# Delta-rule layer: state answers on all four quarters of TensorE, with output weights in two orders, and the gated tokens turned ahead of the solve

## The edit

The outputs of answer_state and answer_new go to the half j ^ h of the PSUM partitions, not to h. For answer_state, whose operands lie on half h, this makes the four products of a head pair use four quarters of the array where they used two; answer_new used four and still does. For the second batch (j = 1) the two heads of a pair now lie in swapped halves. So the projection takes each batch by itself, with 64 stationary columns and its own half of the output partitions: the first with wout, the second with wout_t, which has the same rows with the halves swapped. wout_t is 1 MB more in SBUF, loaded by two transfers ahead of the start of the work. To have the room, one W2 tile fewer is held over to the expert layer: W2 of expert 1 is loaded when the expert layer begins, as that of expert 2 is already. Last, m_turn (the transposes of the gated tokens) stands ahead of solve in TensorE's order, not behind it.

```diff
-        wout = sb("wout", [P, HP, D])
+        wout, wout_t = (sb(n, [P, HP, D]) for n in ("wout", "wout_t"))
...
-        N_WEIGHTS = 7
+        N_WEIGHTS = 9
...
             sp.dma_start(wout[:], Wout.rearrange("(a p) n -> p a n", p=P)).then_inc(weights, 16)
+            by_head = Wout.rearrange("(a h p) n -> h p a n", h=2, p=DH)
+            for h in range(2):
+                sp.dma_start(wout_t[HALF[h]], by_head[1 - h]).then_inc(weights, 16)
...
                     for u in range(3):
                         sp.dma_start(hand.w1[:, u], W1[u].rearrange("(k p) f -> p k f", p=P)).then_inc(hand.w_in[u], 16)
-                        if u < 2:
-                            sp.dma_start(hand.w2[u][:].rearrange("p (f d) -> p f d", d=D),
-                                         W2[u].rearrange("(f p) d -> p f d", p=P)).then_inc(hand.w_in[u], 16)
+                    sp.dma_start(hand.w2[0][:].rearrange("p (f d) -> p f d", d=D),
+                                 W2[0].rearrange("(f p) d -> p f d", p=P)).then_inc(hand.w_in[0], 16)
...
             def answer_state(b):
...
-                tiles(lambda h, j, a: banks(d_ps)[HALF[h], j, a], lambda h, j, a: N[HALF[h], 2 * u + j, a],
+                tiles(lambda h, j, a: banks(d_ps)[HALF[j ^ h], j, a], lambda h, j, a: N[HALF[h], 2 * u + j, a],
                       lambda h, j, a: KQ[HALF[h], b % NK, a, j, 1], start=[0], stop=[])
...
             def answer_new(b):
...
-                tiles(lambda h, j, a: banks(d_ps)[HALF[h], j, a], lambda h, j, a: U[HALF[j], h, a],
+                tiles(lambda h, j, a: banks(d_ps)[HALF[j ^ h], j, a], lambda h, j, a: U[HALF[j], h, a],
                       lambda h, j, a: PT[HALF[j], b % 2, h, a], start=[], stop=[HP - 1]).then_inc(o_ps, 1)
...
             def project(b):
...
                 for a in range(HP):
-                    last = pe.matmul(rest[:, 0, 0:D], OT[:, a].rearrange("p j t -> p (j t)"), wout[:, a],
-                                     start=(a == 0), stop=(a == HP - 1))
+                    for j in range(2):
+                        last = pe.matmul(rest[HALF[j], 0, 0:D], OT[:, a, j], (wout_t if j else wout)[:, a],
+                                         start=(a == 0), stop=(a == HP - 1))
...
-                   (turn_keys, 0), (turn_x, -1), (second, 2), (answer_state, 2), (solve, 2), (m_turn, GATE), (project, 3),
+                   (turn_keys, 0), (turn_x, -1), (second, 2), (answer_state, 2), (m_turn, GATE), (solve, 2), (project, 3),
...
-        hand = Handover(nc, ctx, "m0", cap0, slots0, C_PAIR, 2, 3 * HP * 2 * 2 * C)
+        hand = Handover(nc, ctx, "m0", cap0, slots0, C_PAIR, 1, 3 * HP * 2 * 2 * C)
```

## The computation

```python
def _delta_net(x, Wq, Wk, Wv, Wbeta, b_beta, Wout):      # 16 heads of 64
    Q, K, V = (x @ W).reshape(B, T, H, D)  for Wq, Wk, Wv
    beta = sigmoid(x @ Wbeta + b_beta)
    K = K / maximum(norm(K, axis=-1), EPS)
    def step(W, inp):
        q_t, k_t, v_t, b_t = inp
        pred = einsum('bhij,bhj->bhi', W, k_t)
        W_new = W + b_t[..., None, None] * einsum('bhi,bhj->bhij', v_t - pred, k_t)
        return W_new, einsum('bhij,bhj->bhi', W_new, q_t)
    _, O = lax.scan(step, zeros(B, H, D, D), ...)
    return O.reshape(B, T, H * D) @ Wout

x = x + _delta_net(_layernorm(x), ...)
x = x + _moe(_layernorm(x), Wr, W1, W2)        # top 1 of 8 experts, capacity limit
...
```

## The kernel as it stood

| what | value |
|---|---|
| time, median of 3 | 3028.66 us (3026.42 to 3029.31) |
| profiled execution | 3025.26 us, span 3023.4 us |
| mean granted TensorE clock | 0.979 |
| TensorE busy over the span | 2863.1 us (95%) |
| TensorE, VectorE, ScalarE, GpSimd busy from 300 to 500 us | 198.44, 137.06, 75.83, 72.55 us |
| answers from the state (dl_low<-m_rows,dl_N), TensorE | 66.3 us for 2048 instructions |
| new state (dl_chain<-dl_U,dl_K), TensorE | 37.2 us for 2048 instructions |
| turn of the gated tokens (L894), TensorE | 13.9 us for 64 instructions |

### Profiler output for the unedited kernel

How to read it: one execution, slowest core, us unless ns; L and a number is a source line. 1 busy time by engine, 2 the same in 40 slices (tenths; PEclk the granted TensorE clock), 3 DMA queues, 4 the chain that set the end, 5 groups by cost and what they waited for, 6 DMA issues and landing times. The chain is left out here.

```text
span 3023.4 us, 75789 instructions
## 1 busy us (share of the span) xinstructions
PE 2863.1 (95%) x32180; PEld 1819.9 (60%) x32180; DVE 1663.9 (55%) x3906; ACT 1169.5 (39%) x2019; POOL 469.4 (16%) x331
## 2 busy tenths in 40 slices
PE   5999999999999499997999999999999999999979
PEld 3777777778777377774444454544545445454556
DVE  3767676677676222224566546665466654656431
ACT  2433334333333100003555535555355553555322
POOL 1232333333433301110000000010000100001011
PEclk8999999999999799998999999999999999999979
DMA  6232333323332322204000001000000000000133
GB/s 186 47 61 51 60 54 57 61 54 63 65 64 51 122 79 89 87 16 112 1 1 1 1 5 38 1 13 1 24 19 1 6 1 29 1 1 1 70 100 103
DMA packets 354928, 135.78 MB, mean 45 GB/s; under 512 B 284490, under 2 KB 342709, under 8 KB 354593
## 3 DMA queue, kind: packets, MB, share of 16 engines
q1 hardware_dynamic: 335714, 98.85, 14.5%
q10 hardware_dynamic: 13120, 20.97, 2.1%
q0 software_dynamic: 5760, 11.12, 1.1%
HBM read 79.58 MB, written 55.28 MB: 45 GB/s over the span
## 5 line engine op out<-in xcount | busy, mean ns | idle before, releaser
L1340 ACT ACTIVATE at_E<-at_ring,at_ntop 128x1024 f32<-128x1024 f32 x512 | 570.9, 1115 | 722.5 <-DVE at_ntop L1439 722.3
L1439 DVE TENSOR_REDUCE at_ntop<-at_ring 128x1 f32<-128x1024 f32 x512 | 602.9, 1219 | 246.2 <-PE at_ring L1720 246.2
L1720 PE MATMUL at_ring<-m_rows,at_K 64*128 64x512 f32 x2048 | 510.2, 617 | 3.0 <-ACT at_E L1340 2.6
L1757 PE MATMUL at_mix<-at_E,at_Vs 128*64 128x512 f32 x2048 | 495.9, 605 | 0.0
L1720 PEld LDWEIGHTS at_ring<-m_rows,at_K 64*128 64x128 f32 x2048 | 176.7, 186 | 331.0 <-issue 167.4
L1676 PEld LDWEIGHTS at_ring<-m_w,m_w 128*128 128x128 f32 x1016 | 174.3, 191 | 203.8 <-issue 189.7
L1676 PE MATMUL at_ring<-m_w,m_w 128*128 128x256 f32 x1016 | 288.4, 407 | 0.6 <-ACT m_w L1322 0.6
L1757 PEld LDWEIGHTS at_mix<-at_E,at_Vs 128*64 128x64 f32 x2048 | 124.2, 136 | 181.2 <-issue 156.8
L1103 PE MATMUL m_bank<-m_w,m_hid 128*128 128x256 f32 (+1 forms) x896 | 198.5, 380 | 0.7 <-DVE m_hid L1043 0.7
L1446 DVE RECIPROCAL at_rsum<-at_esum 128x2 f32<-128x2 f32 x256 | 42.2, 165 | 273.4 <-ACT at_E L1340 269.1
L1103 PEld LDWEIGHTS m_bank<-m_w,m_hid 128*128 128x128 f32 (+1 forms) x896 | 158.0, 178 | 38.1 <-issue 7.1
(11 more groups left out here) (212 smaller groups left out, 4011.5 us busy)
## 6 DMA issues: line engine op xcount, KB each, us to landing
dl_g_blocks<-dl_G SPq DMA_DIRECT2D x64, 256.0 KB, 3.9
m_w<-L_ffn_W ACTq DMA_DIRECT2D x10, 1024.0 KB, 7.3
m_w<-L_ffn_w ACTq DMA_DIRECT2D x10, 1024.0 KB, 6.4
dl_t_blocks<-dl_TB SPq DMA_DIRECT2D x32, 256.0 KB, 2.2
slots<-dl_empty SPq DMA_DIRECT2D x25, 260.0 KB, 8.8
m_w<-L_ffn_W SPq DMA_DIRECT2D x6, 1024.0 KB, 9.8
m_w<-L_ffn_w SPq DMA_DIRECT2D x6, 1024.0 KB, 9.3
m_rows<-slots SPq DMA_DIRECT2D x8, 650.0 KB, 4.2
```

The costliest lines, as they stand in the source:

```text
L1340: act.activation(E[:, i], ring[(2 * g + h) % 3][:].rearrange("p i s -> p (i s)"), ACT.Exp, bias=ntop[:, i:i + 1], accum_out=esum[:, i:i + ...
L1439: dve.tensor_reduce(ntop[:, i:i + 1], ring[(2 * g + h) % 3][:].rearrange("p i s -> p (i s)"), AX.X, ALU.max, negate=True).then_inc(ntop_ok, 1)
L1720: last = pe.matmul(ring[(2 * g + h) % 3][:, q], K[HEAD[h], n % 2, t * P:(t + 1) * P], Q[HEAD[h], n % 2, q * 512:(q + 1) * 512], start=True ...
L1757: last = pe.matmul(mix[HEAD[h], q], Vs[:, i], E[:, i, q * 512:(q + 1) * 512], start=(t == 0), stop=(t == TB - 1))
```

## Timing with the edit

The edit hardly moved the run time (+0.32%).

The changed kernel takes 3037.47 us (median of 11 runs, 3034.61 to 3042.8), the kernel before 3027.43 us in the same runs: a ratio of 1.0032, 95% interval 1.0024 to 1.0040. It is slower by 10 us. The profiled execution has a span of 3035.9 us against 3023.4.

A forecast was written before the change was run, and what follows sets the result against it. TensorE was taken to bound the kernel in the delta stage, with a second loop almost as long. From 3028.7 us, 9 came off for the blocks and 3 were added for the start: 3022.5 us, range 3011 to 3032.

The forecast's parts named there:

- The answers' own gain: Answers from the state, on four quarters of the array instead of two: some 0.85 us less TensorE work per block.
- The sum on VectorE as the limit: Delta blocks: solve waits for VectorE's sum, moving forward only 0.1 us; with the turn filling the wait, 0.4 us per block.
- What swallows the gain: Delta blocks: late GpSimd expansion swallows it; about two blocks in three free, leaving 0.28 us x 31 = 9 us.
- the late expansion on GpSimd: Second loop in the delta stage: TensorE waits for it eleven times in 26 blocks, up to 1.7 us.
- The projection costs nothing: Projection: twice the matmuls of half the columns; two halves side by side cost one full matmul, so no change.
- a bad pairing: Projection halves pair less well than the values': 0.5 us more per block, 16 us, about 3038 us; chance of slower 0.11.
- The start: Before TensorE may start: 1 MB of added weights, an estimated 3 us more.
- The sum as written: Whole kernel: 3028.7 - 9 + 3, given as 3022.5 us.

## Review

### Why the prediction was wrong

I forecast 3022.5 us, faster by 6, with a range up to 3032; the kernel takes 3037.5, slower by 10. The main cause: the blocks, which were to bring 9 us, brought nothing (30 of them take 898.3 us, 897.7 before), while the start takes 5.5 us more and the tail behind the last full block 6.8 more. In the blocks 0.23 us was won between the answers and the projection and 0.26 lost from the projection on. Put as steps, per block: the answers with the new order are worth 0.40 us where TensorE has its instructions (7.09 to 6.69 us from the answers from the state to those from U), the projection in halves takes 0.15 of it back (6.85), and waits for instructions grew by 6.3 us in 30 blocks, 0.21 each. Timed in steps against the kernel before, in one job: answers on four quarters with the new order, ratio 0.9990; with the projection in halves and second weights too, but those loaded aside, 1.0015. The whole change, in another job, is at 1.0032. So the gain is 3 us, the halves and the tail that comes with them take 8 (0.15 us per block are 5 of these), and the weights at the start 5.

- **The answers' own gain: right.** I said 0.85 us less work per block. TensorE's busy time for them fell from 66.3 to 38.3 us.
- **The sum on VectorE as the limit: right.** I said that the solve can't start until the sum is there, 1.54 us after the answers begin, and that what comes off is 0.4 us per block with the turn in the gap. The sum still ends after 1.54 us. In blocks without a wait for instructions the way from answers to projection shrank from 3.19 to 2.70 us. The new order costs 0.10 us in the projection behind it (3.90 to 4.00 us with answers and order alone), which I had not foreseen, so 0.4 us is what was left; the size is right in part by luck.
- **What swallows the gain: wrong cause, size near.** I said that the late expansion on GpSimd, 11 waits in 26 blocks, leaves 0.28 us per block. The mean gain between answers and projection was 0.23. But those 11 waits, 11.5 us, were waits of weight loads behind which matmuls still ran; the matmuls stood idle for the expansion only 2.0 us of 800. In the changed kernel both are about the same (10.9 and 1.2 us). What grew was another wait, of which the profile says only "issue", and for which the forecast has no term: between answers and projection it rose from 4.2 to 10.5 us. With the answers alone put on four quarters, the instructions being the same one for one, it rose to 10.3. That it is TensorE's supply of instructions is read from its places, which in all traces are whole multiples of 126.9 records apart (128 records are 256 instructions), and from their moving with instructions put ahead. The expansion isn't ruled out as a smaller part: with the answers alone on four quarters its waits came to 15.8 us on the weight loads and 3.9 on the matmuls, but with idle instructions alone put ahead of the old kernel the first also came to 14.1.
- **The projection costs nothing: wrong, and the step that decided the blocks.** I compared it with the values, which use halves too and take as long as a full matmul. The halves do run side by side at full rate. But the change from full columns to halves and back costs at the edges: from the projection to the answers from U, with the rates between, it is 4.15 us in nearly every block, 3.90 before, 8 us in 32 blocks. Of this 0.10 us comes with the new order and 0.15 with the halves. Done alone in the old order, the split costs 0.34 us per block, since the turn with full columns then stands ahead of it, and made the kernel 13 us slower (9 to 17). I had named a bad pairing as the strongest way to slower, with 16 us and a time of 3038; the time is near by luck, as the pairs follow each other at full rate.
- **The start: right kind, undersized.** I put 1 MB at 3 us from the rate of the four before it; those rows give 3.5 (13.83 us for four). It took 5.5 us in the trace, since those two transfers, each to 64 partitions, moved some 200 GB/s where the others moved 380; with them loaded later the kernel is 5 us faster.
- **The tail: not in the sum.** From the last full block to the experts the changed kernel needs 99.3 us, not 92.5. The projection's added instructions, 32 per block, shift every later instruction against the steps of 256 in which the waits recur. In the last full block a boundary between two such steps then fell 21 records into the joining of the inverse, TensorE waited 1.66 us, and the granted clock was at 1.2 GHz, not 2.4, for 10 us behind it. With 64 idle instructions put ahead of all work this wait vanished, the tail took 96.3 us, and the kernel was 5 us faster; with 192 put ahead of the old kernel, its tail took 99.0 us and it was 4 us slower (ratio 1.0000 to 1.0023). So the position alone can make a loss of this size; some 4 us of the changed kernel's tail are still unexplained.
- **The sum as written** comes to 3022.7 us, not 3022.5; nothing hangs on it.

That TensorE's waits recur every 256 instructions agrees with what the Trainium skill, Runtime: NRT & Kernel Launch, Instruction fetch mechanics, says of instructions arriving in blocks of 16 KiB, 256 at a time. The profile has them: before, 256 packets of 4.19 MB in all on queue q8, after, four more for 1026 more instructions.

```profile
q8 instruction: 256, 4.19, 0.6%
```

```profile
q8 instruction: 260, 4.26, 0.6%
```

The same section calls crossing such a boundary "mostly hidden". Here it is hidden in the long matmuls and at most boundaries, and not always in stages of small products: the waits of the delta layer are 7.1 us in all before and 17.1 after, 10 of 15 and 19 of 28 of them in the answers and the solve.

Two things stay open. What makes a wait at a boundary 0.2 us in one block and 1.7 in another was not found; the traces show only that it comes in or behind stages of small products, and is most often longer when these run faster. And the tail: every kernel with the split or a shift has one of 96 to 102 us, every other one of 92.5 to 94.2, and only part of this is told by the waits that stand in it.

### What to carry to other kernels

A matmul that is as fast in halves as in one piece can still cost at its edges: price the changes of tile shape around it, from the start of the stage before to the start of the stage behind, not by its busy time. Where a stage of many small matmuls is made faster, look at the "issue" waits first, since TensorE may not get its instructions sooner. The order of stages sets the price of an edge: here the same split cost 0.34 us per block behind a stage with full columns and 0.15 behind one on quarters. Any kernel whose instruction count changes also moves the "issue" waits, so a difference of some 4 to 5 us here is within reach of idle instructions alone and is no verdict on the work. And a wait of the weight loads is no idle time of the matmuls: read the two rows side by side.

### What the runs showed of the hardware

- Sixteen small products, 64 instructions, in TensorE's idle time moved the kernel from a ratio of 1.0032 to 1.0014; forty-eight moved the old one from 1 to 1.0012 (1.0000 to 1.0023). The waits moved by exactly as many records as were inserted, modulo 128.
- A projection on full columns took 0.10 us longer when a stage on quarters stood directly ahead of it (3.90 to 4.00 us to the answers from U). Behind a stage in column halves the first weight load on full columns started with its matmul, not 0.21 us ahead of it.
- The same 256-instruction boundary cost 0.39 us behind answers on two quarters and 0.88 behind answers on four.
- Two transfers of 512 KB to 64 partitions each held the DMA engines at a busy share above 1 and moved 204 GB/s, where transfers to 128 partitions moved 383.
- From the wait of 1.66 us on, TensorE's granted clock was at 1.2 GHz for 10 us, with waits of 1.21 and 1.13 us within them (0.57 in the mean of 12 us, 0.78 over 23 us). With the wait of 1.66 us gone it was 0.93 over the like 23 us. The kernel before had waits of 1.24, 1.13 and 1.68 us in the same block, all for other engines, and kept 2.4 GHz (1.00 from 966 to 999 us); what tells the two apart wasn't found.
